# Attention passes with output, mean, variance and gate tiles at other places in TensorE's order; a layer norm phase written as a pipeline

**Trace summary.** How to read it: one execution, slowest core, us unless ns; L and a number is a source line. 1 busy time by engine, 2 the same in 40 slices (tenths; PEclk the granted TensorE clock), 3 DMA queues, 4 the chain that set the end, 5 groups by cost and what they waited for, 6 DMA issues and landing times. The chain is left out here.

```text
span 5419.2 us, 114256 instructions
## 1 busy us (share of the span) xinstructions
PE 4954.9 (91%) x35252; PEld 2589.9 (48%) x35252; DVE 4215.6 (78%) x7371; ACT 3435.5 (63%) x5769; POOL 3942.1 (73%) x3460
## 2 busy tenths in 40 slices
PE   7888699999999999999999999999999985888799
PEld 2333355555555555555555555555555541333344
DVE  6999578788778787887878877878788753999665
ACT  4654476776677677677677667767767754655333
POOL 6999677777777777777777777777777742999400
PEclk8998899999999999999999999999999996999899
DMA  2322433344333443334333443334433321222100
GB/s 86 89 83 80 120 98 95 97 110 107 91 98 101 103 106 96 99 98 110 99 97 98 104 106 98 101 92 110 104 99 96 96 59 34 87 87 83 53 8 8
DMA packets 335451, 485.79 MB, mean 90 GB/s; under 512 B 105049, under 2 KB 112717, under 8 KB 335061
## 3 DMA queue, kind: packets, MB, share of 16 engines
q1 hardware_dynamic: 335316, 484.44, 34.5%
HBM read 107.81 MB, written 3.15 MB: 20 GB/s over the span
## 5 line engine op out<-in xcount | busy, mean ns | idle before, releaser
L1480 POOL TENSOR_TENSOR at_qn<-at_t,at_rn 128x512 f32<-128x512 f32 x768 | 962.4, 1275 | 574.1 <-ACT at_rn L1215 411.7
L1346 DVE TENSOR_REDUCE at_mx<-at_bank_s 128x4 f32<-128x384 f32 x768 | 425.1, 553 | 509.7 <-PE at_bank_s L1050 508.4
L1223 ACT ACTIVATE at_pr<-at_sc 128x384 f32<-128x384 f32 x768 | 396.1, 516 | 660.7 <-DVE at_sc L1350 660.1
L1050 PEld LDWEIGHTS at_bank_s<-at_qk 64*64 64x64 f32 x12288 | 530.7, 133 | 581.3 <-issue 581.3
L1487 POOL TENSOR_TENSOR at_pr<-at_pr,at_rden 128x384 f32<-128x384 f32 x768 | 636.9, 829 | 219.1 <-DVE at_rden L1369 218.5
L1050 PE MATMUL at_bank_s<-at_qk 64*64 64x96 f32 x12288 | 676.0, 249 | 0.0
L691 POOL TENSOR_TENSOR s_hc<-s_h,s_csb 128x512 f32<-128x512 f32 x512 | 636.4, 1277 | 45.7 <-DVE s_h L594 33.1
L471 ACT ACTIVATE s_bank_d<-s_delta,s_decay 128x512 f32<-128x512 f32 x512 | 350.8, 689 | 395.7 <-DVE s_h L594 385.5
L317 PE MATMUL s_bank_y<-s_hc,ident 128*128 128x512 f32 x1024 | 533.3, 647 | 46.2 <-DVE s_y L550 25.7
L1461 POOL TENSOR_TENSOR at_sq<-at_sq 128x512 f32<-128x512 f32 x384 | 488.2, 1271 | 97.4 <-ACT at_sq L1205 97.4
L1060 PEld LDWEIGHTS at_bank_t<-ident,at_pr 128*96 128x96 f32 x3072 | 346.3, 126 | 404.7 <-issue 383.1
(11 more groups left out here) (184 smaller groups left out, 9373.6 us busy)
## 6 DMA issues: line engine op xcount, KB each, us to landing
at_qk<-at_qn SPq DMA_DIRECT2D x1536, 128.0 KB, 2.4
at_vals<-at_vtok SPq DMA_DIRECT2D x384, 192.0 KB, 2.5
s_csb<-ssm_rows SPq DMA_DIRECT2D x256, 256.0 KB, 3.1
at_vals<-at_vtok SPq DMA_DIRECT2D x384, 128.0 KB, 2.5
at_vals<-at_vtok SPq DMA_DIRECT2D x288, 64.0 KB, 2.1
s_bsb<-ssm_rows SPq DMA_DIRECT2D x64, 256.0 KB, 4.2
at_xs<-xT SPq DMA_DIRECT2D x48, 128.0 KB, 2.3
at_w_qk<-in_at_w_qkv SPq DMA_DIRECT2D x96, 64.0 KB, 2.1
```

The costliest lines, as they stand in the source:

```text
L1050: mm = pe.matmul(bank_s[f][rows, i * KB:(i + 1) * KB], qk[rows, r, u, 0, LOOK + c:LOOK + c + QB], qk[rows, r, u, 1, c:c + KB], start=False ...
L1480: pool.tensor_tensor(qn[:, j, half, :], t[:, j, 2 * half, :], rn[:, :], ALU.mult)\
```

**Starting point.**

| | value |
|---|---|
| median of three runs | 5420.63 us |
| profiled execution's own time | 5421.0 us |
| its span | 5419.2 us |
| TensorE busy | 4954.9 us (91%) |
| VectorE busy | 4215.6 us (78%) |
| GpSimd busy | 3942.1 us (73%) |
| ScalarE busy | 3435.5 us (63%) |
| from 1400 to 4400 us (attention): TensorE / VectorE / ScalarE / GpSimd busy | 2901.77 / 2401.60 / 2103.28 / 2338.24 us |
| granted TensorE clock, 1400 to 4400 us | 1.00 |
| granted TensorE clock, 4400 to 4500 us | 0.76 |

**Computes.**

```python
x = _layernorm(x + _L0_attn_ref(x, ...))   # a state-space block
x = _layernorm(x + _L0_ffn_ref(x, ...))    # six layers of local attention and FFN
x = _layernorm(x + _L1_attn_ref(x, ...))   # a second state-space block
x = _layernorm(x + _L1_ffn_ref(x, ...))    # 8 experts, the best 2 of each token
```

```python
for i in range(DEPTH):                                  # DEPTH = 6, 16 heads of 64, window 32
    x = attn_layer(shift_tokens(x), Wqkv[i], q_scale[i], k_scale[i], Wo[i]) + x
    x = ffn_layer(shift_tokens(x), ln_g[i], ln_b[i], W1[i], b1[i], W2[i], b2[i]) + x

def ffn_layer(x, g, bln, W1, b1, W2, b2):
    mu = x.mean(-1, keepdims=True)
    var = ((x - mu) ** 2).mean(-1, keepdims=True)
    xn = (x - mu) / jnp.sqrt(var + 1e-05) * g + bln
    hg = xn @ W1 + b1
    a, gate = jnp.split(hg, 2, -1)
    return a * jax.nn.gelu(gate, approximate=False) @ W2 + b2
```

**Modification.**

- `V_AT`: in slot 4, values 4 and 5 are at places 0 and 2 (before: 4 at place 2), in slot 5 value 6 at place 0 (before: 5 at place 0 and 6 at place 2).
- TensorE: the eight output tiles end at the first place of slot 4 (before: the second), the mean is at place 0 of slot 5 (before: 1), the variance at place 2 of slot 5 (before: slot 6, place 0), the gate tiles at the end of slot 6 and in slot 7; the second linear tile comes behind the turn of slot 0. The SyncE order follows.
- ScalarE: the GELU table is loaded at the head of slot 7, and the order of inverse deviation, centred square and GELU tiles changes; the bias of the norm is added on VectorE.
- VectorE: `rotate` is split in two, with the first gated tile of slot 0 between them; residual, scaling and the denominator of slot 7 are at other places.
- The layer norm phase has two or four buffers for each tile and two banks for each product, loads its table once, and its loops are unrolled: each engine works on up to three sequences in turn.

```diff
@@ -727,7 +727,7 @@
     V_TILES = T // P
-    V_AT = {0: {0: 0}, 1: {0: 1}, 2: {0: 2}, 3: {0: 3}, 4: {2: 4}, 5: {0: 5, 2: 6}, 6: {0: 7}}
+    V_AT = {0: {0: 0}, 1: {0: 1}, 2: {0: 2}, 3: {0: 3}, 4: {0: 4, 2: 5}, 5: {0: 6}, 6: {0: 7}}
     V_MOVES = 16 * (3 * V_TILES - 1)
@@ -948,16 +948,16 @@
                         load_quad(l + 1, 1)
+                    move_values(it, 4)
                     if not first or b >= 1:
...
                         load_out(l)
-                    move_values(it, 4)
                     move_values(it, 5)
+                    move_values(it, 6)
                     move_quad(it, 2)
...
                         load_quad(l + 1, 2)
-                    move_values(it, 6)
                     move_values(it, 7)
@@ -1135,7 +1135,7 @@
                 if prev2:
-                    if h == 0:
+                    if h == 0 and e != 1:
                         linear_up(it - 2, e)
@@ -1144,19 +1144,19 @@
                     if h == 3:
-                        attention_out(it, 2 + e)
+                        for k in ((2,), (3, 4), (5,))[e]:
+                            attention_out(it, k)
                     if h == 4 and e == 0:
-                        attention_out(it, 5)
                         attention_out(it, 6)
-                    if h == 4 and e == 1:
                         attention_out(it, 7)
-                    if h == 5 and e == 1:
+                    if h == 5 and e == 0:
                         mean(it - 1)
-                    if h == 6 and e == 0:
+                    if h == 5 and e == 2:
                         variance(it - 1)
-                    if h == 7 and e == 0:
+                    if h == 6 and e == 2:
                         gate_up(it - 1, 0, it, cur)
-                        gate_up(it - 1, 1, it, cur)
+                    if h == 7 and e < 2:
+                        gate_up(it - 1, 1 + e, it, cur)
 
@@ -1174,8 +1174,8 @@
                         turn(it, h - 4, 1)
-                    if h == 7 and prev:
-                        gate_up(it - 1, 2, it, cur)
+                    if h == 0 and prev2:
+                        linear_up(it - 2, 1)
                     if cur:
@@ -1254,10 +1254,6 @@
 
-            def add_bias(ft):
-                act.wait_ge(xh_ready.sem, xh_ready.at(ft, 1))
-                act.activation(xn[:, :], xn[:, :], ACT.Identity, bias=chan[:, 1:2]).then_inc(xn_ready.sem, 1)
             def gelu(ft, i):
@@ -1269,22 +1265,27 @@
                     scored = prev if h < 3 else cur
+                    gelus = h == 7 and prev
                     v = V_AT.get(h, {}) if cur else {}
...
                         copy_mixed(it, h - 5, prev)
+                    if h == 6 and prev:
+                        inverse_deviation(it - 1)
+                    if gelus:
+                        act.preload_act_table_set(GELU_SET)
                     if cur:
...
                         copy_turned(it, h - 4, 0)
+                    if gelus:
+                        gelu(it - 1, 0)
                     if cur:
                         square_b(it, h)
-                    if h == 7 and prev:
-                        act.preload_act_table_set(GELU_SET)
-                        gelu(it - 1, 0)
+                    if gelus:
                         gelu(it - 1, 1)
+                        gelu(it - 1, 2)
                         if turned:
                             copy_turned(it, h - 4, 1)
-                        gelu(it - 1, 2)
                         act.preload_act_table_set(EXP_LN_SET)
@@ -1292,20 +1293,16 @@
                         copy_values(it, v[1])
-                    if turned and not (h == 7 and prev):
+                    if turned and not gelus:
                         copy_turned(it, h - 4, 1)
-                    if h == 6 and prev:
-                        inverse_deviation(it - 1)
+                    if h == 5 and prev:
+                        center_square(it - 1)
                     if cur:
                         inverse_norm(it, h)
-                    if h == 5 and prev:
-                        center_square(it - 1)
                     if scored:
...
                         copy_values(it, v[2])
-                    if h == 6 and prev:
-                        add_bias(it - 1)
 
@@ -1321,18 +1318,22 @@
         def _(ve):
-            def rotate(it, h):
+            def rotate_high(it, h):
                 j = h % 2
...
                 ve.wait_ge(rt_ready.sem, rt_ready.at(it, 2 * h + 1))
-                low, high = scales[:, 2 * j:2 * j + 1], scales[:, 2 * j + 1:2 * j + 2]
+                high = scales[:, 2 * j + 1:2 * j + 2]
                 ve.scalar_tensor_tensor(out=t[:, j, 1, :], in0=bank_b[:, :], scalar=high, in1=sines[:, j, :],
...
                                         op0=ALU.mult, op1=ALU.mult).then_inc(t_ready.sem, 1)
+            def rotate_low(it, h):
+                j = h % 2
+                low = scales[:, 2 * j:2 * j + 1]
                 ve.wait_ge(sq_ready.sem, sq_ready.at(it, 2 * h + 1))
@@ -1381,6 +1382,10 @@
 
+            def add_bias(ft):
+                ve.wait_ge(xh_ready.sem, xh_ready.at(ft, 1))
+                ve.tensor_scalar(xn[:, :], xn[:, :], chan[:, 1:2], None, ALU.add).then_inc(xn_ready.sem, 1)
             def gated(ft, i):
@@ -1399,9 +1404,11 @@
                     if cur:
-                        rotate(it, h)
+                        rotate_high(it, h)
                     if prev2 and h == 0:
                         gated(it - 2, 0)
+                    if cur:
+                        rotate_low(it, h)
                     if prev2 and h == 2:
@@ -1410,22 +1417,23 @@
                         gated(it - 2, 1)
+                    if prev and h == 4:
+                        residual(it - 1, (it + SEQS - 1) % SEQS)
                     if prev and h == 5:
                         subtract_mean(it - 1)
+                    if prev and h == 6:
+                        scale_normed(it - 1)
+                        add_bias(it - 1)
                     if scored:
...
                         center(it, h - 3, 1)
+                        if h == 7:
+                            denominator(it, h - 3, 0)
                         if cur or h < 2:
                             lay_mask(it, h - 2, 1)
-                        if h == 7:
-                            denominator(it, h - 3, 0)
                     if prev2 and h == 0:
                         gated(it - 2, 2)
-                    if prev and h == 4:
-                        residual(it - 1, (it + SEQS - 1) % SEQS)
-                    if prev and h == 6:
-                        scale_normed(it - 1)
 
@@ -1512,48 +1520,95 @@
         m = Memory(ctx, nc, prefix)
-        res = m.sb("res", [P, T])
-        cen = m.sb("cen", [P, T])
-        sq = m.sb("sq", [P, T])
-        lv = m.sb("lv", [P, T])
-        rstd = m.sb("rstd", [P, T])
-        bank = [m.bank(f"bank{i}") for i in range(2)]
+        res = m.sb("res", [P, 2, T])
+        cen = m.sb("cen", [P, 4, T])
+        sq = m.sb("sq", [P, 2, T])
+        lv = m.sb("lv", [P, 2, T])
+        rstd = m.sb("rstd", [P, 2, T])
+        bank_m = [m.bank(f"bank_m{i}") for i in range(2)]
+        bank_v = [m.bank(f"bank_v{i}") for i in range(2)]
         res_ready, mean_ready, cen_ready = m.counter("res_ready"), m.counter("mean_ready"), m.counter("cen_ready")
         sq_ready, var_ready, lv_ready = m.counter("sq_ready"), m.counter("var_ready"), m.counter("lv_ready")
-        rstd_ready = m.counter("rstd_ready")
+        rstd_ready, x_written = m.counter("rstd_ready"), m.counter("x_written")
         block = ctx.enter_context(nc.Block())
...
         def _(pe):
-            with pe.Fori(0, SEQS) as b:
+            def mean(b):
                 pe.wait_ge(res_ready.sem, b + 1)
-                pe.matmul(bank[0][:, :], const["mean"][:, :], res[:, :], start=True, stop=True).then_inc(mean_ready.sem, 1)
+                if b >= 2:
+                    pe.wait_ge(cen_ready.sem, b - 1)
+                pe.matmul(bank_m[b % 2][:, :], const["mean"][:, :], res[:, b % 2, :],
+                          start=True, stop=True).then_inc(mean_ready.sem, 1)
+            def variance(b):
                 pe.wait_ge(sq_ready.sem, b + 1)
-                pe.matmul(bank[1][:, :], const["mean"][:, :], sq[:, :], start=True, stop=True).then_inc(var_ready.sem, 1)
+                if b >= 2:
+                    pe.wait_ge(lv_ready.sem, b - 1)
+                pe.matmul(bank_v[b % 2][:, :], const["mean"][:, :], sq[:, b % 2, :],
+                          start=True, stop=True).then_inc(var_ready.sem, 1)
+            for k in range(SEQS + 1):
+                if k < SEQS:
+                    mean(k)
+                if k >= 1:
+                    variance(k - 1)
 
...
         def _(act):
-            with act.Fori(0, SEQS) as b:
-                act.preload_act_table_set(EXP_LN_SET)
+            def square(b):
                 act.wait_ge(cen_ready.sem, b + 1)
```

(47 more changed lines are left out.)

**After the run.** New time over old: 0.9896, so faster.

The changed kernel took 5366.42 us (median of 4 runs, 5358.25 to 5370.4), against 5420.38 us before. The ratio is 0.9896, with a 95% interval from 0.9883 to 0.9908: 54 us faster, where 121 us were forecast. It lies outside the stated range.

The account below looks back on a forecast made before the run. TensorE was taken to bound the attention phase, and a serial chain the layer norm phase. 5421 us less 88 us (attention) and 34 us (layer norm) gave 5299, so 5300 us, range 5272 to 5345 us.

Parts of the forecast that it names:

- The layer norm term: Layer norm phase: pipelining the serial chain cuts 66 us to 32 us, so 34 us are saved.
- The attention term: Attention phase: reordering removes TensorE's waits, about 118 us over 48 passes at most, and returns 88 us.
- three quarters of the loss back: Attention passes: of about 2.5 us lost per pass, 88 us in all return; small new waits take the rest.
- a way to the other side: Attention passes: new waits at VectorE's centring and the mean's DMA cost 4 us a pass, giving 5459 us; slower 0.03.

**Why the prediction was wrong: attention gave 7 us instead of 88.**

**The main cause of the measured outcome.** 48 of the 54 us come from the layer norm phase: with its pipeline alone the kernel took 5373.35 us against 5421.06. All reordering in the attention phase, about 3900 us long, brought 7 us more (5366.42), since of the 2.5 us that TensorE waited in each pass 1.9 us were left or came back as waits for other operands.

**The layer norm term had the right mechanism and was too small.** The prediction took 66 us for the serial phase and 3 us per sequence plus 8 us to fill and drain for the pipeline, 32 us, and so 34 us saved. The phase went from 67.1 to 20.5 us, 46.6 us less. The term mis-sized is mainly the time per sequence: the 3 us lay between what TensorE needs at its two clock levels, and 1.93 us were measured, 8.6 us less for 8 sequences. The rest of the phase took 5.1 instead of 8 us. In the changed kernel's VectorE timeline three operations follow each other without a gap; ScalarE's three (0.63, 0.67 and 0.63 us) do as well:

```profile
4468.40 0.69 DVE L1600 TENSOR_TENSOR xT<-ln_cen,ln_rstd 128x512 f32<-128x512 f32 x1
4469.00 0.68 DVE L1595 TENSOR_TENSOR ln_cen<-ln_res,ln_bank_m 128x512 f32<-128x512 f32 x1
4469.72 0.69 DVE L1588 TENSOR_TENSOR ln_res<-xT,x0T 128x512 f32<-128x512 f32 x1
4470.33 0.69 DVE L1600 TENSOR_TENSOR xT<-ln_cen,ln_rstd 128x512 f32<-128x512 f32 x1
```

The matmul instructions of the phase went from 1.1 us at a granted clock of 0.53 to 0.67 us at 0.92. The clock was 0.69 in the first 4.3 us of the pipeline, 0.93 in the next 5 us, in which TensorE never stood idle, and 1.00 after that. So the phase saved more than its waits: TensorE's idle time fell by 31.5 us, and its busy time, for the same 32 instructions, from 32.2 to 17.0 us. The pipeline also loads ScalarE's table once instead of eight times, but that saved nothing: in the serial phase the load ended 3.06 us before the square behind it could start.

```profile
4481.52 1.28 ACT L1537 ACT_TABLE_LOAD   x1
4485.86 0.63 ACT L1539 ACTIVATE ln_sq<-ln_cen 128x512 f32<-128x512 f32 x1 [3.06 <-DVE ln_cen L1552]
```

**The attention term failed at "three quarters of the loss back".** That step added up TensorE's waits (92 us of 3000, 2.5 us a pass) and took three quarters of them, 1.8 us a pass and 88 us in all, as time that comes back. The old waits did shrink from 2.5 to 0.7 us a pass, but a wait that ends only shows the next operand that is not much earlier. A pass takes 79.46 instead of 80.05 us, 0.6 us less: 1.9 us of waits were left or came anew. They are 0.67 us for the biased tile, 0.60 us for a sum of squares in slot 6, 0.27 and 0.20 us in slot 7, and 0.2 us in slot 0. Three operands moved, and each has its price; a run tells what it was:

- *The bias on VectorE.* It was taken for a cheap operation on an engine with 20% idle. It takes 1.38 us there (0.71 us on ScalarE before), and the gate tile waits 0.67 us for it in every pass. With the bias back on ScalarE, in front of the inverse norm, the kernel took 5344.4 us, 22 us less. It is slow in the 47 passes in which it runs beside GpSimd's adds, and only there. The timelines of slot 6 of the changed kernel, VectorE first and then GpSimd:

```profile
2067.93 1.08 DVE L1382 SCALAR_TENSOR_TENSOR at_xn<-at_cen,at_chan,at_rstd 128x512 f32<-128x512 f32 x1
2069.05 1.38 DVE L1387 TENSOR_SCALAR at_xn<-at_xn,at_chan 128x512 f32<-128x512 f32 x1
...
2067.20 1.28 POOL L1474 TENSOR_TENSOR at_t<-at_t 128x512 f32<-128x512 f32 x1
2068.43 1.72 POOL L1476 TENSOR_TENSOR at_t<-at_t 128x512 f32<-128x512 f32 x1
```

  and in the last pass, where GpSimd has no more work:

```profile
4441.50 0.75 DVE L1382 SCALAR_TENSOR_TENSOR at_xn<-at_cen,at_chan,at_rstd 128x512 f32<-128x512 f32 x1 [4.21 <-ACT at_rstd L1255]
4442.29 0.49 DVE L1387 TENSOR_SCALAR at_xn<-at_xn,at_chan 128x512 f32<-128x512 f32 x1
```

  The same two operations take 1.08 and 1.38 us beside GpSimd and 0.75 and 0.49 us alone, and GpSimd's second add takes 1.72 instead of 1.27 us. The ends fit turns at one resource: GpSimd's first add ends at 2068.5, the scaling at 2069.0, the second add at 2070.15, the bias at 2070.4 us. The Trainium skill, page "SBUF — State Buffer", section "Who interferes with whom", says that a VectorE instruction with two SBUF inputs, or a `tensor_scalar` in a two-port mode, contends with GpSimd for a shared port pair, and that the later one is blocked until the first is done. The trace agrees with the order; each of the last three ends 0.14 to 0.21 us sooner than it would if its time alone began only at the end of the one before. That the resource is this port pair is argued from the timing, not shown by a run of its own. With the bias back on ScalarE the second add still took 1.73 us, so it is the scaling that holds up the add, and the add that holds up the bias. Before the change the scaling stood where GpSimd was idle and took 0.74 us in all passes.

- *The early centred square on ScalarE.* It stands in front of the inverse norm of slot 5 now. The inverse norm, GpSimd's products and its sum of squares of slot 6 come later, and the norm tile (TensorE's sum of these squares per head) waits 0.60 us. With the square behind the inverse norm that wait went, but the variance waited 1.42 us and the kernel took 5393.3 us (one run), 27 us more: the early square is worth its price.

- *The GELU table load at the head of slot 7.* Its 1.28 us delay the squares and the first copy of the turned probabilities; the norm of slot 7 waits 0.27 us and the mix 0.20 us. With the load and the first GELU tile behind the squares both waits went, but the third gate tile waited 1.50 us and the kernel took 5429.3 us, so the early load earns 63 us net of its price of about 0.5 us a pass. The prediction aimed it at the wait of slot 0 for the probabilities, which fell from 0.75 to under 0.2 us; with the late load that wait stayed at 0.16 us, since TensorE lost its time one tile earlier, so no run shows the fall to be this load's work alone.

**What was left out: the passes at layer boundaries.** The mean starts 3.0 instead of 4.5 us behind the first projection of slot 5, and three value copies now stand in SyncE's order in front of the copies that the mean needs; once a layer four weight loads stand there too, as they did before. The prediction named a late DMA only as a way to the other side. Five passes became 81.7 to 81.8 us long. With the four loads issued behind these copies the kernel took 5354.3 us, 12 us less.

In the traces 46 passes at 79.46 us would give 27 us. The five long passes take back 11.4 us, the five behind them 4.9 us (up to 81.14 us long), small differences in the others 3.0 us, and the end of the phase, from the last full pass on, 2.9 us. The first mean comes 0.5 us earlier, and so the layer norm phase starts 5.5 us earlier. Only the weight loads' part was isolated by a run.

The runs with the bias back on ScalarE and with the loads behind the copies took off 22 and 12 us, each alone. Even their sum, 34 us, if it all came, would leave attention at about 41 us instead of 88 (an estimate; the two were not run together).

**What to carry to other kernels.**

At an unchanged clock, TensorE's waits in a saturated phase are an upper bound for what reordering can give, not a sum to be collected: for each wait, look at how much earlier the next operand could come, and expect the second latest to set the time. Before an operation moves to an engine with idle time, see what GpSimd does at its new place: here the operation with two SBUF inputs took 1.4 times as long on VectorE beside GpSimd's adds, and the `tensor_scalar` from SBUF 2.8 times. A short serial phase whose TensorE sits at the lower clock can be worth more as a pipeline than its waits say: here the matmul instructions went from 1.1 to 0.67 us, and that gave 15 of the 46.6 us.

**What was not expected of the hardware.**

- `tensor_scalar` on 128x512 float32 in SBUF: 0.49 us with GpSimd at rest, 1.38 us beside its adds.
- Issuing took SyncE's queue about 0.6 us per DMA (four loads 2.29 us, eight copies 5.18 us), with the DMA engines 71% busy in that stretch: the copy for the mean waited for all issues in front of it.
- The granted clock of the layer norm phase rose from 0.53 to 0.92 when its waits were overlapped, with the same number of matmuls.
